# Which matrix products of an attention kernel are issued as four 32-column matmuls, and in what order two kinds of product follow each other

## The chip, the cores and the metric

The kernel runs on one core of a Trainium2 chip. The core has TensorE (PE in the profile, its weight loads PEld), VectorE (DVE), ScalarE (ACT), GpSimd (POOL) and SyncE (SP, which here issues the DMAs). The metric is the device time of one execution in microseconds.

## The reference

Two layers follow each other on x of shape 2 x 2048 x 256. The first is causal attention with 16 heads of 16 columns, the second a product with a 256 x 256 matrix after both sides were rounded to int8:

```python
x = _layernorm(x + attn(x, Wq, Wk, Wv, Wo))
x = _layernorm(x + int8_matmul(x, rhs))
# attn: Q, K, V = x Wq^T, x Wk^T, x Wv^T in 16 heads of 16
#   scores = 0.25 * Q K^T, -inf where the key lies behind the query
#   O = softmax(scores) V;  result O Wo^T
```

## The kernel before, in words

**Groups and steps.** Four heads are one group, so two batches of 16 heads make eight groups, 0 to 7. The 2048 queries of a group are four chunks of 512 columns, the keys 16 blocks of 128. A step (`STEPS`) is one chunk against one block of keys; by causality a group has 4 + 8 + 12 + 16 = 40 steps. In a chunk's last four steps the queries that lie ahead of the keys are left out, so the products there are 512, 384, 256 and 128 columns wide.

**What TensorE does in a step.** It makes the scores of the four heads, transposed (`ps_score`, issued in `product` at L687; keys stationary, 128 columns of them, queries moving). ScalarE takes the exponential of each (L926). There are three banks for scores, so the fourth product waits until the first exponential is done. At the end of the step comes the product of probabilities and values (`values`, L727, float32, as four matmuls with 32 stationary columns each), of the step two before.

**Row maxima, the items.** The exponential needs the maximum of each query's row ahead of it. For this the scores of the next group are also made the other way round, queries stationary, in 80 items per group (`ITEMS`): two heads, 128 queries, up to 512 keys. VectorE takes the maximum of an item's two banks (`ps_max`, L974); two items fit (`MAX_SLOTS`), so a third waits for VectorE. 32 items of a group lie on the diagonal: they are 128 to 512 columns wide, and a small matmul adds the mask to each bank (L704). The other 48 are all 512 wide. Once a chunk's items are done, TensorE turns its maxima (L712) and they go through ScalarE, GpSimd and DMA into extra rows of the next group's queries.

**Two forms of a product.** `product` issues it whole, as one matmul of 128 stationary columns (L685), or in quads, as four matmuls of 32 stationary columns that write 32 partitions each (L687). Before the change all scores and all items off the diagonal are in quads, except that the front part issues every item whole; items on the diagonal are whole everywhere. The values product always has 32 columns, turns and projections never.

**What sets the order.** PE runs its program in order. Which items stand behind which score product is fixed when the program is built: `quota` walks through the steps, counts TensorE columns (`at`), keeps a time at which each of the two item slots is free, and places an item after a score product when its slot is free and the pace allows it. When the next item is on the diagonal, it asks for both slots and places two items at once, charging `2 * FORM` columns for the two changes of form. It searches the largest pace with which all items fit. `STREAM` says which items run beside a group: for groups 0 to 5 the rest of this group's and the first of the next (80 items), for group 6 ("full") 110 items, for group 7 ("last") none; there the projection, the normalisations and the int8 product of finished chunks run instead.

**The front part** turns x and the weights, projects queries, keys and values (L610, L617, float32, whole) and puts the first items of group 0 between them (`FRONT_QUOTA`).

Of the kernel before, what the change touches and what calls it, by code (L numbers as in the profile page):

```python
# [26 lines left out]
P = 128  # L27
# [8 lines left out]
CH = 512  # L36
TPC = CH // P
# [4 lines left out]
MAX_SLOTS = 2  # L42
PAIR = 2
# [25 lines left out]
def build(nc, x, wq, wk, wv, wo, ffn, out):  # L69
# [8 lines left out]
    STACK = len(Q_TERMS) * DH  # L78
# [30 lines left out]
    QUADS = 4  # L109
    QW = P // QUADS  # L110

    LAG, BATCH = 2, 1
    FORM, LOAD, READ, READ_FROM = 230, 256, 2.5, 340

    def quota(stream):
# [3 lines left out]

        made = lambda m: PAIR * (max(ITEM_COLS[m] // PAIR, LOAD) + (P if masked(m) else 0))  # L120
        masked = lambda m: ITEMS[m][1] == ITEMS[m][0] // TPC
        read = lambda m: READ_FROM + READ * ITEM_COLS[m]

        def place(pace, early):
            at, done, free, seen, n, out = 0, 0, [0] * MAX_SLOTS, 0, 0, []
            for k, (c, kb) in enumerate(STEPS):
                out.append([])
                for j in range(HG):
                    at += max(CH - skip(c, kb), LOAD)
                    both = n + 1 < len(stream) and masked(stream[n][1])  # L130
                    if n < len(stream) and free[(n + both) % MAX_SLOTS] <= at + early and seen * pace <= at:
                        at += 2 * FORM * both
                        for n in range(n, n + 1 + both):
                            at = max(at, free[n % MAX_SLOTS]) + made(stream[n][1])
                            done = max(done, at) + read(stream[n][1])
                            free[n % MAX_SLOTS] = done
                            seen += read(stream[n][1])
                        n += 1
                    out[k].append(n)
                if k % BATCH == BATCH - 1:  # L140
                    at += sum(HG * (CH - skip(*STEPS[k - back])) for back in range(LAG, LAG + BATCH))
            return out if n == len(stream) else None
# [98 lines left out]
    with ExitStack() as ctx:  # L241
# [167 lines left out]
        with nc.Block() as block:  # L409
# [172 lines left out]
            def _(pe):  # L582
# [69 lines left out]
                def front():  # L652
# [7 lines left out]
                    for n in range(XCHUNKS):  # L660
                        for u in range(UNITS_X):
# [10 lines left out]
                            for m in range(done, FRONT_QUOTA[n][u]):  # L672
# [3 lines left out]
                                item(0, 0, m, quads=False)  # L676
# [4 lines left out]
                def product(bank, w, stack, moving, quads=True, stop=True):  # L681
# [9 lines left out]
                def item(q, p, n, quads=True):  # L691
# [7 lines left out]
                    for t in range(PAIR):  # L699
                        bank, j = ps_max[:, n % MAX_SLOTS * PAIR + t, :], h * PAIR + t  # L700
                        m = product(bank, w, QS[0:STACK, p, i // TPC, j, i % TPC * P:i % TPC * P + P],
                                    KS[0:STACK, p, b, j, 0:w], quads and not diag, stop=not diag)
# [28 lines left out]
                def group(q, p):  # L731
# [4 lines left out]
                    for k, (c, kb) in enumerate(STEPS):  # L736
# [5 lines left out]
                        for j in range(HG):  # L742
# [4 lines left out]
                                    QS[0:KROWS, p, c, j, s:CH]).then_inc(s_st, 1)  # L747
# [562 lines left out]
```

## Time and profile before

| | |
|---|---|
| median of 3 runs | 1058.02 us (1057.57 to 1058.78) |
| the profiled execution | 1058.02 us, its span 1056.3 us |
| PE busy | 979.4 us, 93% of the span |
| DVE busy | 819.4 us, 78% |
| ACT busy | 706.4 us, 67% |
| POOL busy | 263.0 us, 25% |
| mean granted TensorE clock | 0.985 |

Busy time of PE has to be read with care: matmuls are pipelined, and the end of each is modelled, so two that follow at once overlap in the profile. What a product costs is read from the start of one to the start of the next. The same holds for ACT and DVE to a smaller degree: the printed mean of an instruction is longer than the distance at which they follow each other. A group of steps can be found in the trace by its repeated pattern; group 0 runs from 132.8 us, groups 1 to 5 start at 236.7, 340.7, 444.6, 548.5 and 652.4 (each counted from its first values product), group 6 at 756.5, and group 7 ends in the last values product at 1021.8.

### The profile page before, as it was taken

How to read it: one execution, taken by the hardware profiler on the slowest of the kernel's cores; microseconds unless marked ns; L12 is line 12 of the kernel's file. 1: busy time of each engine (PE TensorE's matmuls, PEld its weight loads, DVE VectorE, ACT ScalarE, POOL GpSimd, SP SyncE). 2: the span in 40 equal slices, each digit the busy share in tenths (PEclk: the TensorE clock that was granted, in tenths of full speed). 3: DMA queues.
4: the chain of work that ended last, by engine and by line, in shares of the span. 5: the costliest groups of instructions: out<-in, count | busy, mean ns of one | idle time of the engine just before them, and what ended most of it. 6: DMA issues, size and time to landing. Idle time of an engine off the chain costs nothing.

```text
span 1056.3 us, 29207 instructions
## 1 busy us (share of the span) xinstructions
PE 979.4 (93%) x12280; PEld 441.5 (42%) x12280; DVE 819.4 (78%) x1083; ACT 706.4 (67%) x1471; POOL 263.0 (25%) x435
## 2 busy tenths in 40 slices
PE   8999899999999999999999999999999788999962
PEld 5565444434434443444344434443433333434331
DVE  4566687787777878787878787878797896599797
ACT  3444487778777878787878777877756456677730
POOL 3534521121102120202020202020201102556544
PEclk9999999999999999999999999999999899999995
DMA  5667500012011201120112011200120600415501
GB/s 169 184 181 231 164 10 8 8 30 75 8 38 37 72 4 39 37 73 3 37 38 72 8 32 38 72 21 24 38 67 8 158 5 3 116 41 164 143 32 50
DMA packets 71815, 66.97 MB, mean 63 GB/s; under 512 B 15112, under 2 KB 65608, under 8 KB 71684
## 3 DMA queue, kind: packets, MB, share of 16 engines
q1 hardware_dynamic: 71684, 65.10, 22.1%
q8 instruction: 97, 1.59, 0.6%
q14 instruction: 34, 0.28, 0.1%
HBM read 43.25 MB, written 21.35 MB: 61 GB/s over the span
## 4 chain that ended last, share of the span: by engine, by line
PE 73%; DVE 14%; ACT 6%; DMA 2%; issue 2%; POOL 1%; SPq 1%; POOLq 0%; DVEq 0%; ACTq 0%
PE ps_acc L727 20%; PE ps_score L687 18%; PE ps_max L687 14%; DVE block_max L974 9%; PE ps_max L685 8%; ACT PR L926 5%; PE ps_score L610 5%; PE ps_score L617 2%; PE ps_max L704 2%; PE ps_max L801 1%; DMA end_slots<-heads_out 1%; DVE stats L1088 1%; DMA V<-heads_out 1%; PE ps_acc L591 1%; DMA PR<-in_L_attn_Wk 1%
## 5 line engine op out<-in xcount | busy, mean ns | idle before, releaser
L974 DVE TENSOR_REDUCE block_max<-ps_max 128x2 f32<-128x1024 f32 (+3 forms) x640 | 652.0, 1061 | 183.2 <-PE ps_max L704 118.5
L926 ACT ACTIVATE PR<-ps_score 128x512 f32<-128x512 f32 (+3 forms) x1280 | 616.6, 536 | 216.0 <-PE ps_score L687 201.7
L687 PE MATMUL ps_score<-QS,KS 99*32 99x512 bf16 (+3 forms) x5120 | 393.3, 351 | 23.0 <-ACT PR L926 15.5
L727 PE MATMUL ps_acc<-PR,VG 128*32 128x512 f32 (+3 forms) x2560 | 294.1, 533 | 0.0
L687 PEld LDWEIGHTS ps_score<-QS,KS 99*32 99x32 bf16 x5120 | 134.1, 95 | 255.6 <-ACT PR L926 129.6
L687 PE MATMUL ps_max<-KS,QS 96*32 96x512 bf16 x2880 | 221.5, 381 | 18.7 <-DVE block_max L974 16.2
L1196 POOL TENSOR_SCALAR_AFFINE_SELECT PR<-PR 128x512 f32<-128x512 f32 x128 | 81.1, 634 | 312.9 <-ACT PR L926 312.0
L685 PE MATMUL ps_max<-KS,QS 96*128 96x512 bf16 (+3 forms) x560 | 130.8, 310 | 2.5 <-issue 1.8
L687 PEld LDWEIGHTS ps_max<-KS,QS 96*32 96x32 bf16 x2880 | 68.3, 96 | 126.7 <-DVE block_max L974 74.3
L704 PE MATMUL ps_max<-mask_q,ident_b 128*128 128x128 bf16 x512 | 98.5, 220 | 0.0
L727 PEld LDWEIGHTS ps_acc<-PR,VG 128*32 128x32 f32 x2560 | 72.1, 110 | 46.5 <-issue 6.3
L685 PEld LDWEIGHTS ps_max<-KS,QS 96*128 96x128 bf16 x560 | 53.9, 98 | 73.9 <-issue 32.4
L1204 POOL CAST max_parts<-neg_max 16x128 bf16<-16x128 f32 (+1 forms) x31 | 8.8, 283 | 269.0 <-ACT neg_max L909 267.6
L610 PE MATMUL ps_score<-PR,wT 128*128 128x512 f32 x128 | 60.3, 597 | 0.7 <-ACT neg_max L888 0.7
L1183 POOL TENSOR_TENSOR end_slots<-PR,end_slots 128x512 bf16<-128x512 f32 x32 | 37.0, 1155 | 63.6 <-ACT end_slots L875 63.6
L704 PEld LDWEIGHTS ps_max<-mask_q,ident_b 128*128 128x128 bf16 x512 | 50.4, 98 | 2.5 <-issue 2.3
L870 ACT CAST end_slots<-ps_score 128x512 bf16<-128x512 f32 x32 | 18.8, 586 | 45.3 <-PE ps_score L610 45.3
L610 PEld LDWEIGHTS ps_score<-PR,wT 128*128 128x128 f32 x128 | 23.3, 190 | 20.7 <-issue 17.9
L1188 POOL COPY VG<-V 128x256 f32<-128x256 f32 x32 | 12.6, 394 | 74.7 <-PE ps_acc L727 74.4
L617 PE MATMUL ps_score<-wT,PR 128*128 128x256 f32 x128 | 30.1, 380 | 0.0
L1023 DVE TENSOR_TENSOR PR<-ps_score,end_slots 128x512 f32<-128x512 f32 x32 | 21.8, 683 | 8.0 <-ACT end_slots L870 7.0
L914 ACT COPY accS<-ps_acc 128x512 f32<-128x512 f32 x32 | 19.4, 606 | 10.8 <-PE ps_acc L727 10.8
(124 smaller groups left out, 506.7 us busy)
## 6 DMA issues: line engine op xcount, KB each, us to landing
QS<-qparts SPq DMA_DIRECT2D x192, 64.0 KB, 2.3
KS<-kparts SPq DMA_DIRECT2D x192, 64.0 KB, 2.4
qparts<-end_slots SPq DMA_DIRECT2D x16, 384.0 KB, 5.0
kparts<-end_slots SPq DMA_DIRECT2D x16, 384.0 KB, 5.4
PR<-in_L_attn_x SPq DMA_DIRECT2D x8, 512.0 KB, 4.3
heads_out<-accS SPq DMA_DIRECT2D x124, 32.0 KB
end_slots<-in_L_attn_x SPq DMA_DIRECT2D x4, 512.0 KB, 10.1
out_y<-end_slots SPq DMA_DIRECT2D x8, 256.0 KB, 2.1
```

What stands on the lines that cost most here:

```text
L610: m = pe.matmul(bank, wT[:, w, mh, nh * P:nh * P + P], xT[:, n % 2, mh, :], start=mh == 0, stop=mh == HALVES - 1)
L617: m = pe.matmul(bank[:, t * D:t * D + D], xT[:, n % 2, mh, tile * P:tile * P + P], wT[:, 2, mh, :], start=mh == 0, stop=mh == HALVES - 1)
L685: return pe.matmul(bank[:, 0:w], stack, moving, start=True, stop=stop)
L687: m = pe.matmul(bank[t * QW:t * QW + QW, 0:w], stack[:, t * QW:t * QW + QW], moving, start=True, stop=stop)
L704: m = pe.matmul(bank[:, w - P:w], ident_b[:, :], mask_q[:, :], start=False, stop=True)
L727: m = pe.matmul(ps_acc[EYE * j:EYE * j + EYE, s:CH], VG[:, kb, j, :], PR[:, k % 4, j, 0:CH - s], start=kb == 0, stop=k == LAST[c])
L914: act.copy(accS[:, c % 2, :], ps_acc[:, :]).then_inc(s_accS, 1)
L926: act.activation(PR[:, k % 4, j, 0:w], ps_score[:, score_slot(pos), 0:w], ACT.Exp, scale=SCALE).then_inc(s_exp, 1)
L974: dve.tensor_reduce(block_max[:, h * PAIR:h * PAIR + PAIR, i, b], ps_max[:, slot_at:slot_at + PAIR, 0:w], AX.X, ALU.max).then_inc(s_reduce ...
L1023: dve.tensor_tensor(rest[:, q % RESTS, :], ps_score[:, u % 3, :], parts[:, n % 2, u, 0, :], ALU.subtract)\
L1183: pool.tensor_tensor(parts[:, n % 2, u, 2, :], rest[:, q % RESTS, :], parts[:, n % 2, u, 1, :], ALU.subtract).then_inc(part3, 1)
L1196: pool.affine_select(out=block, in_=block, compare_op=ALU.is_ge, fill=0.0, base=0, pattern=[[0, HG], [1, P]], channel_multiplier=-1).then_ ...
```

## The change

A product goes in quads only when it is at least `WIDE` = 384 columns wide and does not lie on the diagonal (`in_quads`). So scores of 256 and 128 columns are issued whole (16 + 16 per group), and items off the diagonal, all 512 wide, go in quads in the front part too. `quota` no longer places two diagonal items at once: each is placed alone, as soon as one slot is free. It charges `FORM` columns, now 288 and not 230, wherever two products in a row differ in form, also for scores and at the end of a step.

```diff
--- before.py
+++ after.py
@@ -106,38 +106,39 @@
         full=[(0, n) for n in range(AHEAD, NI)] + [(1, n) for n in range(NI)],
         last=[])
 
-    QUADS = 4
+    QUADS, WIDE = 4, 384
     QW = P // QUADS
+    in_quads = lambda w, diag=False: w >= WIDE and not diag
 
     LAG, BATCH = 2, 1
-    FORM, LOAD, READ, READ_FROM = 230, 256, 2.5, 340
+    FORM, LOAD, READ, READ_FROM = 288, 256, 2.5, 340
 
     def quota(stream):
 
 
 
-
-        made = lambda m: PAIR * (max(ITEM_COLS[m] // PAIR, LOAD) + (P if masked(m) else 0))
-        masked = lambda m: ITEMS[m][1] == ITEMS[m][0] // TPC
+        made = lambda m: PAIR * (max(ITEM_COLS[m] // PAIR, LOAD) + (P if ITEMS[m][1] == ITEMS[m][0] // TPC else 0))
         read = lambda m: READ_FROM + READ * ITEM_COLS[m]
 
         def place(pace, early):
-            at, done, free, seen, n, out = 0, 0, [0] * MAX_SLOTS, 0, 0, []
+            at, done, free, seen, n, out, quads = 0, 0, [0] * MAX_SLOTS, 0, 0, [], True
             for k, (c, kb) in enumerate(STEPS):
                 out.append([])
                 for j in range(HG):
-                    at += max(CH - skip(c, kb), LOAD)
-                    both = n + 1 < len(stream) and masked(stream[n][1])
-                    if n < len(stream) and free[(n + both) % MAX_SLOTS] <= at + early and seen * pace <= at:
-                        at += 2 * FORM * both
-                        for n in range(n, n + 1 + both):
-                            at = max(at, free[n % MAX_SLOTS]) + made(stream[n][1])
-                            done = max(done, at) + read(stream[n][1])
-                            free[n % MAX_SLOTS] = done
-                            seen += read(stream[n][1])
+                    at += max(CH - skip(c, kb), LOAD) + FORM * (quads != in_quads(CH - skip(c, kb)))
+                    quads = in_quads(CH - skip(c, kb))
+                    if n < len(stream) and free[n % MAX_SLOTS] <= at + early and seen * pace <= at:
+                        i, b, w, _ = ITEMS[stream[n][1]]
+                        at = max(at, free[n % MAX_SLOTS]) + made(stream[n][1]) + FORM * (quads != in_quads(w, b == i // TPC))
+                        quads = in_quads(w, b == i // TPC)
+                        done = max(done, at) + read(stream[n][1])
+                        free[n % MAX_SLOTS] = done
+                        seen += read(stream[n][1])
                         n += 1
                     out[k].append(n)
                 if k % BATCH == BATCH - 1:
+                    at += FORM * (not quads)
+                    quads = True
                     at += sum(HG * (CH - skip(*STEPS[k - back])) for back in range(LAG, LAG + BATCH))
             return out if n == len(stream) else None
 
@@ -673,12 +674,12 @@
                                 if m == 0:
                                     pe.wait_ge(ready, 2)
                                     pe.wait_ge(f_copied, 2)
-                                item(0, 0, m, quads=False)
+                                item(0, 0, m)
                             done = FRONT_QUOTA[n][u]
                         if n == FRONT_TURN:
                             turn_first_maxima()
 
-                def product(bank, w, stack, moving, quads=True, stop=True):
+                def product(bank, w, stack, moving, quads, stop=True):
 
 
                     if not quads:
@@ -688,7 +689,7 @@
                                       start=True, stop=stop)
                     return m
 
-                def item(q, p, n, quads=True):
+                def item(q, p, n):
 
                     i, b, w, h = ITEMS[n]
                     if n in FIRST_ITEM:
@@ -699,7 +700,7 @@
                     for t in range(PAIR):
                         bank, j = ps_max[:, n % MAX_SLOTS * PAIR + t, :], h * PAIR + t
                         m = product(bank, w, QS[0:STACK, p, i // TPC, j, i % TPC * P:i % TPC * P + P],
-                                    KS[0:STACK, p, b, j, 0:w], quads and not diag, stop=not diag)
+                                    KS[0:STACK, p, b, j, 0:w], in_quads(w, diag), stop=not diag)
                         if diag:
                             m = pe.matmul(bank[:, w - P:w], ident_b[:, :], mask_q[:, :], start=False, stop=True)
                     m.then_inc(s_piece, 1)
@@ -744,7 +745,7 @@
                             at_least(pe, s_exp, score_base(g) + pos - behind(pos) + 1)
                             bank = ps_score[:, score_slot(pos), :]
                             product(bank, CH - s, KS[:, p, kb // TPC, j, kb % TPC * P:kb % TPC * P + P],
-                                    QS[0:KROWS, p, c, j, s:CH]).then_inc(s_st, 1)
+                                    QS[0:KROWS, p, c, j, s:CH], in_quads(CH - s)).then_inc(s_st, 1)
                             while n < QUOTA[kind][k][j]:
                                 on, m = STREAM[kind][n]
                                 item(*groups[on], m)
```

The names in the rows below: `ps_score` are scores, `ps_max` items, `ps_acc` the values product; 32x512 is a matmul of 32 stationary and 512 moving columns, x4 four of them in a row. A line number of the changed kernel is one higher.

On PE, the third and fourth step of group 3, where the scores are 256 and then 128 wide. Before:

```order
L712 MATMUL ps_score<-ident,maxes 16x128
L687 MATMUL ps_score<-QS,KS 32x256 x8
L687 MATMUL ps_max<-KS,QS 32x512 x8
L687 MATMUL ps_score<-QS,KS 32x256 x8
L727 MATMUL ps_acc<-PR,VG 32x512 x4
L687 MATMUL ps_score<-QS,KS 32x128 x4
L687 MATMUL ps_max<-KS,QS 32x512 x8
L687 MATMUL ps_score<-QS,KS 32x128 x12
```

and now:

```order
L713 MATMUL ps_score<-ident,maxes 16x128
L686 MATMUL ps_score<-QS,KS 128x256 x2
L688 MATMUL ps_max<-KS,QS 32x512 x8
L686 MATMUL ps_score<-QS,KS 128x256 x2
L728 MATMUL ps_acc<-PR,VG 32x512 x4
L686 MATMUL ps_score<-QS,KS 128x128
L688 MATMUL ps_max<-KS,QS 32x512 x8
L686 MATMUL ps_score<-QS,KS 128x128 x2
L688 MATMUL ps_max<-KS,QS 32x512 x8
L686 MATMUL ps_score<-QS,KS 128x128
L728 MATMUL ps_acc<-PR,VG 32x384 x4
```

The scores there are now single matmuls, each run of them stands between matmuls of 32 columns, and one more item stands in the fourth step.

On PE, the 21st step of group 3, where several diagonal items stand close together (of the changed kernel the first two thirds of the step). Before:

```order
L687 MATMUL ps_score<-QS,KS 32x512 x4
L685 MATMUL ps_max<-KS,QS 128x384
L704 MATMUL ps_max<-mask_q,ident_b 128x128
L685 MATMUL ps_max<-KS,QS 128x384
L704 MATMUL ps_max<-mask_q,ident_b 128x128
L685 MATMUL ps_max<-KS,QS 128x384
L704 MATMUL ps_max<-mask_q,ident_b 128x128
L685 MATMUL ps_max<-KS,QS 128x384
L704 MATMUL ps_max<-mask_q,ident_b 128x128
L687 MATMUL ps_score<-QS,KS 32x512 x12
L727 MATMUL ps_acc<-PR,VG 32x512 x4
```

and now:

```order
L688 MATMUL ps_score<-QS,KS 32x512 x4
L686 MATMUL ps_max<-KS,QS 128x128
L705 MATMUL ps_max<-mask_q,ident_b 128x128
L686 MATMUL ps_max<-KS,QS 128x128
L705 MATMUL ps_max<-mask_q,ident_b 128x128
L688 MATMUL ps_score<-QS,KS 32x512 x4
L686 MATMUL ps_max<-KS,QS 128x128
L705 MATMUL ps_max<-mask_q,ident_b 128x128
L686 MATMUL ps_max<-KS,QS 128x128
L705 MATMUL ps_max<-mask_q,ident_b 128x128
L688 MATMUL ps_score<-QS,KS 32x512 x4
```

Two items (four banks) stood together; now one item (two banks) stands between two score products.

On PE, the front part, between two projections. Before:

```order
L685 MATMUL ps_max<-KS,QS 128x512 x2
L617 MATMUL ps_score<-wT,PR 128x256 x4
L685 MATMUL ps_max<-KS,QS 128x512 x2
L617 MATMUL ps_score<-wT,PR 128x256 x4
L685 MATMUL ps_max<-KS,QS 128x512 x2
```

and now:

```order
L688 MATMUL ps_max<-KS,QS 32x512 x8
L618 MATMUL ps_score<-wT,PR 128x256 x4
L688 MATMUL ps_max<-KS,QS 32x512 x8
L618 MATMUL ps_score<-wT,PR 128x256 x4
L688 MATMUL ps_max<-KS,QS 32x512 x8
```

The items stand where they stood, in the other form.

Counted over the whole order of PE, a run of whole matmuls enclosed by matmuls of 32 columns (or the reverse) occurs so often:

| stretch | before | now |
|---|---|---|
| up to the first values product | 5 changes of form | 55 |
| each of groups 0 to 5 | 40 changes (20 runs of whole matmuls: 16 of diagonal items, 4 turns) | 98 (49 runs: 28 of diagonal items alone, 16 of narrow scores alone, 5 with a turn or mixed) |
| group 6 | 48 | 108 |
| group 7 | 100 | 94 |

## Rows read from the trace of the kernel before

**Rows 1.** The page, part 1: busy time of PE
```profile
PE 979.4 (93%) x12280; PEld 441.5 (42%) x12280; DVE 819.4 (78%) x1083; ACT 706.4 (67%) x1471; POOL 263.0 (25%) x435
```

**Rows 2.** The page, part 4: chain that ended last, by engine
```profile
PE 73%; DVE 14%; ACT 6%; DMA 2%; issue 2%; POOL 1%; SPq 1%; POOLq 0%; DVEq 0%; ACTq 0%
```

**Rows 3.** Busy time by stretch: two steady groups, then group 6
```profile
core 0: us, PE busy (x) PEld busy (x) DVE busy (x) ACT busy (x) POOL busy (x), PEclk, DMA share, GB/s
132.80:236.70 103.90, 101.78 (x1484) 44.04 (x1476) 82.29 (x85) 79.64 (x169) 16.82 (x37) 1.00 0.06 13
...
444.60:548.50 103.90, 101.78 (x1480) 44.08 (x1477) 82.06 (x85) 79.52 (x169) 17.03 (x37) 1.00 0.14 38
...
756.50:897.10 140.60, 123.83 (x1688) 48.16 (x1685) 115.48 (x123) 81.89 (x170) 18.20 (x36) 0.98 0.20 48
```

**Rows 4.** Timeline of PE in group 3: start, duration, line, matmuls
```profile
481.15 0.60 PE L687 MATMUL ps_score<-QS,KS 99*32 99x512 bf16 x8
481.68 0.39 PE L685 MATMUL ps_max<-KS,QS 96*128 96x512 bf16 x1
...
482.74 0.22 PE L704 MATMUL ps_max<-mask_q,ident_b 128*128 128x128 bf16 x1
482.89 0.62 PE L687 MATMUL ps_score<-QS,KS 99*32 99x512 bf16 x8
...
484.86 0.22 PE L685 MATMUL ps_max<-KS,QS 96*128 96x128 bf16 x1
484.92 0.22 PE L704 MATMUL ps_max<-mask_q,ident_b 128*128 128x128 bf16 x1
...
486.03 0.27 PE L685 MATMUL ps_max<-KS,QS 96*128 96x256 bf16 x1
486.14 0.22 PE L704 MATMUL ps_max<-mask_q,ident_b 128*128 128x128 bf16 x1
...
493.51 1.05 PE L727 MATMUL ps_acc<-PR,VG 128*32 128x512 f32 x8
494.37 0.30 PE L687 MATMUL ps_score<-QS,KS 99*32 99x256 bf16 x4
494.48 0.62 PE L687 MATMUL ps_max<-KS,QS 96*32 96x512 bf16 x8
494.92 0.53 PE L687 MATMUL ps_score<-QS,KS 99*32 99x256 bf16 x12
```

**Rows 5.** Timeline of PE in group 0, a 128-wide score product
```profile
133.68 0.23 PE L687 MATMUL ps_score<-QS,KS 99*32 99x128 bf16 x4
133.73 0.61 PE L687 MATMUL ps_max<-KS,QS 96*32 96x512 bf16 x8
```

**Rows 6.** Timeline of PE in group 3, four score products without items
```profile
500.67 1.60 PE L687 MATMUL ps_score<-QS,KS 99*32 99x512 bf16 x16
502.20 0.28 PE L685 MATMUL ps_max<-KS,QS 96*128 96x256 bf16 x1
```

**Rows 7.** VectorE maxima: their group (groups 0-5), six in a row
```profile
L974 DVE TENSOR_REDUCE block_max<-ps_max 128x2 f32<-128x1024 f32 (+2 forms) x481 | 490.0, 1062 | 128.5 <-PE ps_max L704 86.2 <-PE ps_max L687 39.2 <-issue 0.2
...
764.48 6.95 DVE L974 TENSOR_REDUCE block_max<-ps_max 128x2 f32<-128x1024 f32 x6 [0.39 <-PE ps_max L687]
```

**Rows 8.** Group 6: PE at its longest stall, a stretch behind
```profile
821.40 0.34 PE L687 MATMUL ps_score<-QS,KS 99*32 99x384 bf16 x4
824.92 1.05 PE L687 MATMUL ps_max<-KS,QS 96*32 96x512 bf16 x8 [3.18 <-DVE block_max L974]
...
824.00:826.00 2.00, 1.08 (x12) 0.52 (x16) 1.99 (x2) 0.00 (x0) 0.00 (x0) 0.50 0.26 70
```

**Rows 9.** Timeline of PE in the front part
```profile
117.39 1.88 PE L610 MATMUL ps_score<-PR,wT 128*128 128x512 f32 x4
119.11 0.60 PE L685 MATMUL ps_max<-KS,QS 96*128 96x512 bf16 x2
119.54 1.89 PE L617 MATMUL ps_score<-wT,PR 128*128 128x256 f32 x8
```


## Predicted before the changed kernel was run

> **What bounds the kernel now.** I read the busy times first: PE 93% of the span, DVE 78%, ACT 67% [rows 1]. The chain that ended last runs through PE for 73%, DVE for 14% [rows 2]. Then a table by stretch: each of the groups 0 to 5 takes 103.9 to 104.1 us, group 6 140.6 us, with DVE busy 82.1 us in a steady group and 115.5 us in group 6 [rows 3]. So PE bounds the steady groups and DVE group 6. How full PE is must be worked out from start to start.
>
> One full-width product takes 0.22 us in either form: two score products in quads and then a change of form take 481.68 - 481.15 = 0.53 us, and two item products in quads 494.92 - 494.48 = 0.44 us [rows 4]. A 256-wide product takes 0.11 us in quads (494.37 to 494.48) and 0.11 whole (486.03 to 486.14). A 128-wide one takes 0.06 whole (484.86 to 484.92) [rows 4] and 0.05 in quads (133.68 to 133.73) [rows 5]. A full values product takes 0.86 us (493.51 to 494.37) [rows 4].
>
> A change of form is visible too. From quads to whole: 0.53 us where two products cost 0.43 to 0.44, so 0.10. From whole to quads: the mask matmul at 482.74 is followed after 0.15 us, though another 128-wide whole matmul follows after 0.06, so 0.09 [rows 4]. A way there and back costs 0.19 us.
>
> The work of a steady group, by these: 224 products of 512 columns (112 scores, 96 of items in quads, 16 on the diagonal) at 0.218 are 48.8 us; 32 of 384 at 0.165 (three quarters of a full one) 5.3; 32 of 256 at 0.115 3.7; 32 of 128 and 64 masks at 0.059 5.7; values products 28 full ones at 0.86 and 4 of each shorter width, in proportion, 29.3; turns 0.4 (an estimate). That is 93.2 us. Twenty ways there and back add 3.8, so 97.0. The group takes 104.0, so PE waits about 7.0 us in it. Those waits are short. One kind is for ACT: four score products without an item between them take 502.20 - 500.67 = 1.53 us where 0.98 with the change of form would do [rows 6]. The other is for DVE, whose maxima of full items follow each other at (6.95 - 1.22) / 5 = 1.15 us [rows 7], 1.22 being the last one's own length.
>
> **The change part by part.**
>
> *Narrow scores whole.* It removes matmul instructions, but no time on PE: 0.11 against 0.11 and 0.05 against 0.06. ACT reads the same banks. What it adds is changes of form, because the values product at the end of each step is always in 32 columns and the off-diagonal items between the scores are in quads. The order has 16 runs of narrow scores alone in a steady group and one more in a run with a turn: 17 ways there and back, 17 x 0.19 = 3.2 us.
>
> *Diagonal items one by one.* They were 16 runs of two, now 28 runs alone and a few merged with narrow scores: 12 more, 12 x 0.19 = 2.3 us. In return the items are more even for DVE. It stood idle 128.5 us before its maxima in six groups, 86.2 of them until a mask matmul [rows 7], which is the pairs' doing at least in part. But in a steady group DVE has some 20 us to spare, so its idle time costs nothing there; only PE's waits for it do. Both parts together are 58 changes, 29 ways there and back, 5.5 us.
>
> What becomes of the 7.0 us of waits? PE gets slower by 5.5 and ACT and DVE don't, which shortens waits for them; more even diagonal items shorten them too. Against that the order now has steps with one item next to steps with four (the 21st and 22nd of group 3), and DVE needs 4 x 0.61 to 4 x 1.15 us for four. I take 1 us less in waits. The bounds: all 7.0 gone gives 102.5 (1.5 us less than before), none gone 109.5, and with as much again of new waits as a third of the old ones 112. The value I take, 104.0 + 5.5 - 1.0 = 108.5, is nearest to what the rows price. Six groups: 6 x 4.5 = +27 us.
>
> *Front part.* Its items stand between projections, which are whole. A projection of 4 matmuls starts at 117.39, the item at 119.11 after 4 x 0.43, the next projection 0.43 after it: PE is without a gap [rows 9], so a change of form has no cover. Up to the first values product the order has 50 more changes, 25 ways there and back: +4.8 us. That whole to quads behind a float32 matmul costs the same is shown by no row; bounds 0 and 7.
>
> *Group 6.* DVE bounds it, so 60 more changes on PE (5.7 us) are covered by PE's own waits: PE's products there take 93.2 us and some 12 for the 30 items more (22 pairs of full products at 0.44, 8 diagonal items at 0.3), and 48 changes 4.6, so 110 of 140.6. DVE is busy 115.5 of 140.6 [rows 3]; the rest is its idle time at the ends, where no items stand, and between. Singly placed diagonal items should close some of these gaps. There is also one long stall: PE stands still from the end of the score product of 821.40 to 824.92, waiting for DVE, and behind it the granted clock is 0.50, that is 1.2 GHz, and the following products take twice their time [rows 8]. DVE's other work at that place stays, so the stall stays in my estimate. I take -4 us; bounds -14 (DVE without gaps between items, and the clock never lowered) and +6 (all changes on the path).
>
> *Group 7.* Six changes fewer, -0.6 us. The planner's new constants act only through the order. The turns of maxima shift by at most one step; their DMAs have three steps or more to land, so nothing waits.
>
> The sum: 27 + 4.8 - 4 - 0.6 = +27.2 us on the profiled execution's 1058.0, which is also the median of the runs: 1085.
>
> A rule of the Trainium skill speaks for the change. "TensorE: Matmul & The Clock Gate", in the section on the 56 ns gap, says that matmuls never start less than about 25 ns apart, however narrow. By that a 128-wide product in quads takes at least 100 ns, and issuing it whole saves 0.04 us in each of 128 products, an estimate of 5 us, and the sum would be 1080. The row shows four such matmuls in 0.05 us [rows 5], so the measurement decides against it here.
>
> **The rivals.**
>
> *The changes fall into waits.* PE stops in front of a score or an item for ACT or DVE anyway; where a change of form stands there, it costs nothing. For it: 7.0 us of waits per group, some of them in the narrow steps. Against: at 0.5 us each, as in rows 6, 7.0 us are some 14 places in a steady group, against 98 changes of form. If the steady groups lose only 2 us each: 12 + 4.8 - 4 - 0.6 = +12, 1070. Chance 0.18.
>
> *Faster: the pairs were what made PE wait.* A pair is placed only when the later slot comes free, it keeps DVE idle until its masks are in, then floods it, and PE stops at the next item. Taken apart, the waits go. All gone gives -1.5 us per steady group and up to -14 in group 6: -9 + 4.8 - 14 - 0.6 = -19, 1039. It decides once more than 5.5 of the 7.0 us go. Against it: the waits of rows 6 are for ACT, which pairs don't touch. Chance 0.09, most of it nearer to 1050.
>
> *New waits.* Steps with a single item run at ACT's pace, those with four at DVE's. 112 us per steady group, nothing gained in group 6: 48 + 5 + 0 = +53, 1111. For it: four diagonal items follow within one step twice. Against it: a step's DVE work is still 2 us on average of 2.6. Chance 0.12.
>
> **How the numbers follow.** Forecast 0.57, its own range 1075 to 1096; the rivals 0.18, 0.09, 0.12; the rest, 0.04, lies at no change. What a measurement can't tell from no change is 0.2%, 2 us. Faster by more 0.09, within 0.03, slower 0.88. The range that holds 8 in 10 reaches down into the first rival and up towards the last: 1065 to 1103.
>
> **What would show it.** In the profile after: steady groups of about 108.5 us, of equal length; the front up to the first values product longer by 4.8; group 6 a little shorter than 140.6. A narrow score whole must follow a values product after 0.10 more than one in quads did, and take no less time. ACT and DVE have the same busy time. The forecast is wrong if steady groups stay at 104 or below (waits gone), if a change between a float32 projection and quads costs nothing, or if group 6 grows.

## The result and the profile after

The changed kernel takes 1074.24 us, median of four runs (1073.15 to 1074.58), the one before 1057.8 (1056.65 to 1058.78). The ratio is 1.0154, with the 95% interval 1.0137 to 1.0172: 16.4 us slower.

The profiled execution of the changed kernel took 1081.2 us, 7 more than its median. Its mean granted clock was 0.978, that of the four others 0.985 to 0.988; in its trace the TensorE clock stood at its lower level for 10 us behind the front part. Where that matters below it is said. First the page: the busy times, and the chain that ended last, by engine.

```profile
PE 1014.5 (94%) x11656; PEld 416.3 (39%) x11656; DVE 826.0 (77%) x1083; ACT 716.4 (66%) x1471; POOL 264.0 (24%) x435
...
PE 81%; DVE 10%; ACT 4%; DMA 2%; issue 1%; SPq 1%; POOL 1%; POOLq 0%; DVEq 0%; ACTq 0%
```

Against [rows 1] and [rows 2] PE's busy time rises from 979.4 to 1014.5 us and its share of the chain from 73 to 81%, DVE's falls from 14 to 10%, ACT's from 6 to 4%. Fewer matmul records (11656 for 12280) come with more time. Next the table by stretch: start and end of each in us, its length, then busy time and count of PE, PEld, DVE, ACT and POOL, the granted clock, and the DMA share. The stretches are groups 0, 3, 6 and 7.

```profile
140.80:248.80 108.00, 106.89 (x1381) 40.56 (x1380) 82.97 (x85) 80.75 (x168) 16.07 (x34) 0.98 0.05 12
...
461.70:568.20 106.50, 105.38 (x1383) 40.61 (x1382) 83.29 (x85) 80.95 (x170) 17.16 (x37) 1.00 0.14 37
781.10:919.10 138.00, 125.75 (x1592) 46.72 (x1591) 115.68 (x123) 83.69 (x169) 18.17 (x36) 0.99 0.19 48
919.10:1045.00 125.90, 114.76 (x1054) 50.62 (x1057) 102.48 (x278) 84.25 (x180) 70.74 (x101) 0.97 0.38 102
```

Group 3 now takes 106.5 us where it took 103.9, and DVE and ACT have about the busy time they had [rows 3]. Groups 1, 2, 4 and 5 are as long as group 3 to 0.1 us. Group 0 shows 108.0, with the clock at 0.98. Group 6 went from 140.6 to 138.0, group 7 from 124.7 to 125.9. The timeline of PE at the start of group 3 (start, duration, line, operation) shows what a narrow score costs now:

```profile
461.41 0.39 PE L686 MATMUL ps_score<-QS,KS 99*128 99x256 bf16 x2
461.73 1.06 PE L728 MATMUL ps_acc<-PR,VG 128*32 128x512 f32 x8
462.73 0.23 PE L686 MATMUL ps_score<-QS,KS 99*128 99x128 bf16 x1
462.89 0.61 PE L688 MATMUL ps_max<-KS,QS 96*32 96x512 bf16 x8
463.43 0.28 PE L686 MATMUL ps_score<-QS,KS 99*128 99x128 bf16 x2
```

The two 256-wide scores at 461.41 take 0.32 us until the values product, 0.23 and one change of form of 0.09. The 128-wide one at 462.73 takes 0.16, 0.06 and 0.10. The values product takes 1.00 us until the whole matmul behind it starts, where it took 0.86 until a product in quads [rows 4]. The matmuls themselves cost what they did; each change costs 0.09 to 0.14 us in these rows.

The same accounting as in the prediction, from start to start, for a steady group: 93.2 us of products as before, 98 changes at 0.095 us 9.3, together 102.5. The group takes 106.4 to 106.5 us, so PE waits 3.9 us where it waited 7.0. DVE's group of maxima, for groups 0 to 5:

```profile
L975 DVE TENSOR_REDUCE block_max<-ps_max 128x2 f32<-128x1024 f32 (+2 forms) x481 | 496.4, 1063 | 139.2 <-PE ps_max L688 77.4 <-PE ps_max L705 57.2 <-issue 0.2
```

Its idle time is 139.2 us for 128.5 [rows 7], but only 57.2 of it ends with a mask matmul, where 86.2 did.

The front part, again the timeline of PE, up to the first score product of group 0:

```profile
123.46 0.61 PE L688 MATMUL ps_max<-KS,QS 96*32 96x512 bf16 x8
124.00 1.98 PE L611 MATMUL ps_score<-PR,wT 128*128 128x512 f32 x4
125.92 0.61 PE L688 MATMUL ps_max<-KS,QS 96*32 96x512 bf16 x8
126.47 1.99 PE L618 MATMUL ps_score<-wT,PR 128*128 128x256 f32 x8
...
132.75 0.40 PE L688 MATMUL ps_score<-QS,KS 99*32 99x512 bf16 x4 [1.27 <-POOL KS L1277]
```

and that first score product in the kernel before:

```profile
125.72 0.40 PE L687 MATMUL ps_score<-QS,KS 99*32 99x512 bf16 x4 [1.69 <-POOL KS L1276]
```

It starts 7.03 us later. Not all of this is the front items': the first of them already starts 0.54 us later, and the wait for GpSimd in front of the score is 0.4 us shorter. These are the first and the last item in this form, before:

```profile
49.40 0.59 PE L685 MATMUL ps_max<-KS,QS 96*128 96x512 bf16 x2 [1.83 <-issue]
...
123.43 0.60 PE L685 MATMUL ps_max<-KS,QS 96*128 96x512 bf16 x2
```

and now:

```profile
49.94 0.61 PE L688 MATMUL ps_max<-KS,QS 96*32 96x512 bf16 x8 [1.66 <-issue]
...
130.86 0.61 PE L688 MATMUL ps_max<-KS,QS 96*32 96x512 bf16 x8
```

They are 74.03 us apart before and 80.92 now. So the front items' form costs PE 6.9 us, of which 0.4 falls into the wait: 6.5 us at the first score product.

From an item in the front (two products) 0.54 us passes until the next projection (it was 0.43), and a projection that was 1.72 us [rows 9] now lasts 1.92 (124.00 to 125.92). That is 0.31 us for each way there and back, not 0.19, in each of the places where a projection stands between two such items. The time at the projection has two parts, the change behind it and a longer first matmul. In narrow windows on the timeline the single records can be seen, here the weight load (PEld) and the first two of the four matmuls of that projection:

```profile
124.00 0.19 PEld L611 LDWEIGHTS ps_score<-PR,wT 128*128 128x128 f32 x1 [0.42 <-issue]
...
124.00 0.70 PE L611 MATMUL ps_score<-PR,wT 128*128 128x512 f32 x1
...
124.54 0.59 PE L611 MATMUL ps_score<-PR,wT 128*128 128x512 f32 x1
```

and the weight load of the projection at 117.39 in the kernel before:

```profile
117.18 0.19 PEld L610 LDWEIGHTS ps_score<-PR,wT 128*128 128x128 f32 x1
```

The first matmul lasts 0.11 us longer than the next, and its weight load starts only with it, at 124.00, behind 0.42 us in which no load ran. Before the change the load started at 117.18, 0.21 us ahead of its matmul. A load of bf16 weights has a mean of 95 to 98 ns in the groups of both pages, this one takes 190. So a change of form also keeps a weight load from being done ahead of time, and for float32 weights that shows as 0.1 us more. That it is the load's length that makes the difference is read from these records and was not tried apart.

Last, the stretch behind the front part in the profiled execution:

```profile
134.00:144.00 10.00, 10.00 (x72) 2.36 (x64) 4.91 (x6) 5.13 (x13) 3.26 (x7) 0.51 0.26 71
```

The clock is 0.51, 1.2 GHz, for 10 us, behind a PE wait of 1.27 us for GpSimd. In the kernel before it is at this level for 3.4 us at the same place. The difference, 6.8 us at half speed, is worth at most 3.4 us of the profiled execution, an estimate. The rows give 2.6: from the first score product to the start of group 0 it takes 8.05 us where it took 7.08, and group 0 takes 108.0 where groups 1 to 5 take 106.4 to 106.5. Whether the change makes it more likely can't be said from single executions: in the kernels below with a whole front the lower level comes there for 3 or 10 us or not at all.

### The profile page after: what moved, and what is told of

The parts are those of the page before. It is cut to its first block, busy times and chain, and to the rows that moved or that the text cites. A ratio compares the mean times of both kernels' runs of the same rounds, so it can differ in the third digit from the quotient of the medians.

```text
span 1079.5 us, 27959 instructions
## 1 busy us (share of the span) xinstructions
PE 1014.5 (94%) x11656; PEld 416.3 (39%) x11656; DVE 826.0 (77%) x1083; ACT 716.4 (66%) x1471; POOL 264.0 (24%) x435
## 4 chain that ended last, share of the span: by engine, by line
PE 81%; DVE 10%; ACT 4%; DMA 2%; issue 1%; SPq 1%; POOL 1%; POOLq 0%; DVEq 0%; ACTq 0%
PE ps_acc L728 21%; PE ps_score L688 18%; PE ps_max L688 15%; PE ps_max L686 8%; DVE block_max L975 6%; PE ps_score L611 5%; ACT PR L927 3%; PE ps_score L686 3%; PE ps_max L705 3%; PE ps_score L618 3%; PE ps_max L802 2%; DMA end_slots<-heads_out 1%; PE ps_acc L592 1%; DVE stats L1089 1%; DMA row_sums<-accS 1%
## 5 line engine op out<-in xcount | busy, mean ns | idle before, releaser
L927 ACT ACTIVATE PR<-ps_score 128x512 f32<-128x512 f32 (+3 forms) x1280 | 628.1, 537 | 229.0 <-PE ps_score L688 142.4
L688 PE MATMUL ps_score<-QS,KS 99*32 99x512 bf16 (+1 forms) x4096 | 347.4, 377 | 12.8 <-ACT PR L927 10.6
L688 PE MATMUL ps_max<-KS,QS 96*32 96x512 bf16 x3072 | 236.1, 383 | 10.9 <-DVE block_max L975 8.5
L688 PEld LDWEIGHTS ps_score<-QS,KS 99*32 99x32 bf16 x4096 | 104.7, 95 | 202.4 <-ACT PR L927 94.4
L686 PE MATMUL ps_max<-KS,QS 96*128 96x384 bf16 (+3 forms) x512 | 128.8, 305 | 3.5 <-DVE block_max L975 2.8
L705 PE MATMUL ps_max<-mask_q,ident_b 128*128 128x128 bf16 x512 | 102.8, 221 | 0.0
L686 PEld LDWEIGHTS ps_max<-KS,QS 96*128 96x128 bf16 x512 | 48.9, 98 | 97.0 <-issue 45.2
L686 PE MATMUL ps_score<-QS,KS 99*128 99x256 bf16 (+1 forms) x256 | 54.7, 257 | 3.3 <-ACT PR L927 1.7
L686 PEld LDWEIGHTS ps_score<-QS,KS 99*128 99x128 bf16 x256 | 21.2, 98 | 84.0 <-ACT PR L927 70.6
L1205 POOL CAST max_parts<-neg_max 16x128 bf16<-16x128 f32 (+1 forms) x31 | 8.8, 285 | 127.4 <-ACT neg_max L910 125.8
```

The lines of the kernel that those rows point to most:

```text
L686: return pe.matmul(bank[:, 0:w], stack, moving, start=True, stop=stop)
L688: m = pe.matmul(bank[t * QW:t * QW + QW, 0:w], stack[:, t * QW:t * QW + QW], moving, start=True, stop=stop)
L705: m = pe.matmul(bank[:, w - P:w], ident_b[:, :], mask_q[:, :], start=False, stop=True)
L927: act.activation(PR[:, k % 4, j, 0:w], ps_score[:, score_slot(pos), 0:w], ACT.Exp, scale=SCALE).then_inc(s_exp, 1)
```

## The experiments

All eight ran beside the kernel before. "Steady group" is the length of one of groups 1 to 5; within a kernel they agree to 0.2 us, and the kernel before and the one with front items in quads, whose groups are the same, both show 103.9, which makes them a finer measure than the total, which the clock moves by some us. "Waits" is its length less 93.2 us of products and 0.095 us for each change of form, so it is worked out, not read.

### Narrow scores whole, alone

```diff
-                                    QS[0:KROWS, p, c, j, s:CH]).then_inc(s_st, 1)
+                                    QS[0:KROWS, p, c, j, s:CH], quads=CH - s >= 384).then_inc(s_st, 1)
```

> The kernel before, with one part of the change: scores of 256 and 128 columns whole, order and all else as before. The order then has 62 changes of form in a steady group, 22 more (11 ways there and back, at 0.19 us 2.1 us). Theory A (each change is paid in full, the waits stay at 7 us): steady groups 106.1 us, six of them +12.6 us, total about 1070. Theory B (PE stops for ACT in the narrow steps anyway, and changes there fall into these stops): steady groups 104.0 to 105.0, total 1059 to 1064. If narrow products in quads were dearer than whole ones: below 1057.8.

Measured: 1067.78 us against 1058.57, ratio 1.0097 (1.0074 to 1.0119). Group 3 by stretch:

```profile
449.70:555.40 105.70, 103.41 (x1381) 42.19 (x1380) 82.14 (x85) 79.55 (x168) 17.03 (x37) 1.00 0.14 38
```

105.7 us, 1.8 more than before, for 22 changes: 0.082 each. Of the 2.1 us of PE work only 0.3 fell into waits. Theory A holds, nearly; the waits of PE are mostly elsewhere than at the narrow scores. A narrow product in quads is not dearer than a whole one.

### Front items in quads, alone

```diff
-                                item(0, 0, m, quads=False)
+                                item(0, 0, m)
```

> The kernel before, with one part of the change: off-diagonal items of the front part in quads. 46 changes more up to the first values product, 23 ways there and back. At the price of the steady groups (0.19 us) +4.4 us, 1062. If a change from whole to quads costs more next to a float32 projection, as the changed kernel's front suggests (0.31 us there and back: projection 1.92 us where it was 1.72, items 0.54 where they were 0.43), +7.1 us, 1065. If the front had slack: 1058. Steady groups 104.0 in any case.

Measured: 1063.77 us against 1058.57, ratio 1.0051 (1.0032 to 1.007). Group 3:

```profile
451.80:555.70 103.90, 101.78 (x1480) 44.15 (x1477) 82.01 (x85) 79.47 (x169) 17.00 (x37) 1.00 0.14 36
```

The steady group is untouched. The 5.2 us lie between the two prices, and the interval (3.4 to 7.4) takes in both. The timeline decides for 0.31: here too, the first and the last front item in quads are 80.91 us apart (51.27 to 132.18), 6.9 more than before, and the wait behind them is 0.4 us shorter.

### The new order with the old forms

The changed kernel, but scores always in quads and front items whole:

```diff
-                                    KS[0:STACK, p, b, j, 0:w], in_quads(w, diag), stop=not diag)
+                                    KS[0:STACK, p, b, j, 0:w], not front and not diag, stop=not diag)
...
-                                    QS[0:KROWS, p, c, j, s:CH], in_quads(CH - s)).then_inc(s_st, 1)
+                                    QS[0:KROWS, p, c, j, s:CH], True).then_inc(s_st, 1)
```

> The changed kernel's order (diagonal items one by one) with the forms of before: all scores in quads, front items whole. 72 changes in a steady group, 32 more than before (16 ways there and back, 3.1 us). Theory A (the even order takes waits away, the waits fell because pairs went): the waits fall from 7 to about 4 us, steady groups 104.0, group 6 138, total 1056. Theory B (the order does nothing to the waits, they shrink only because changes fall into them): changes half absorbed, steady groups 105.5, total 1064. All paid: 107.1, 1073.

Measured: 1057.59 us against 1058.57, ratio 0.9993 (0.9972 to 1.0014). Groups 3 and 6:

```profile
449.20:553.60 104.40, 103.09 (x1482) 42.07 (x1479) 83.11 (x85) 80.96 (x169) 17.12 (x37) 1.00 0.15 39
762.30:899.60 137.30, 124.35 (x1692) 47.86 (x1689) 115.57 (x123) 83.75 (x170) 18.17 (x36) 0.99 0.21 49
```

The planner is the changed kernel's, so it still charges for narrow scores as if they were whole. 104.4 us with 72 changes, where 40 took 103.9: 3.0 us more PE work, 0.5 more time, so the waits fell by 2.5. Group 6 fell from 140.6 to 137.3. This is theory A, within half a us; half absorbed would have been 105.5.

### Diagonal items and masks in quads

The kernel before, with no change of form left but at the turns. Front items stay whole.

```diff
-                                    KS[0:STACK, p, b, j, 0:w], quads and not diag, stop=not diag)
-                        if diag:
+                                    KS[0:STACK, p, b, j, 0:w], quads, stop=not diag)
+                        if diag and not quads:
                             m = pe.matmul(bank[:, w - P:w], ident_b[:, :], mask_q[:, :], start=False, stop=True)
+                        if diag and quads:
+                            for z in range(QUADS):
+                                m = pe.matmul(bank[z * QW:z * QW + QW, w - P:w], ident_b[:, z * QW:z * QW + QW],
+                                              mask_q[:, :], start=False, stop=True)
```

> The kernel before, with diagonal items and their masks in quads too, outside the front part. 8 changes of form left in a steady group (the turns), 32 fewer, 16 ways there and back: 3.0 us less PE work. If changes of form are what PE pays, and four narrow matmuls take no more than one (0.06 us at 128 columns): steady groups 101 to 102.5, total 1040 to 1050. If matmuls can't start closer than 25 ns, a 128-wide product or mask in quads takes 0.10 instead of 0.06: 64 masks and 16 products are 3.3 us more, steady groups 104 to 105, total 1058 to 1064.

Measured: 1041.42 us against 1058.57, ratio 0.9842 (0.9821 to 0.9863). Group 3, and the timeline of PE at two 128-wide diagonal items:

```profile
437.90:539.30 101.40, 98.70 (x1865) 45.97 (x1861) 81.96 (x85) 79.54 (x170) 17.16 (x37) 1.00 0.16 40
...
444.85 0.23 PE L687 MATMUL ps_max<-KS,QS 96*32 96x128 bf16 x4
444.91 0.23 PE L707 MATMUL ps_max<-mask_q,ident_b 128*32 128x128 bf16 x4
444.97 0.23 PE L687 MATMUL ps_max<-KS,QS 96*32 96x128 bf16 x4
445.03 0.23 PE L707 MATMUL ps_max<-mask_q,ident_b 128*32 128x128 bf16 x4
445.09 0.23 PE L687 MATMUL ps_max<-KS,QS 96*32 96x128 bf16 x4
445.14 0.23 PE L707 MATMUL ps_max<-mask_q,ident_b 128*32 128x128 bf16 x4
445.20 0.23 PE L687 MATMUL ps_max<-KS,QS 96*32 96x128 bf16 x4
```

Seven products in a row, each of four matmuls, 128 columns wide, start 0.05 to 0.06 us apart: 15 ns a matmul on average. The floor of about 25 ns between starts that the Trainium skill gives ("TensorE: Matmul & The Clock Gate", the section on the 56 ns gap) does not show here, for matmuls of 32 stationary columns that write different partitions. The steady group is 101.4 us, 2.5 less for 32 changes fewer: 0.08 each.

### The same, with diagonal items placed one by one

The kernel above, and in the planner:

```diff
-                    both = n + 1 < len(stream) and masked(stream[n][1])
+                    both = 0
```

> All products of the groups in quads, masks included, and diagonal items placed one by one (the planner charges nothing for a change of form). 8 changes of form in a steady group, as in the kernel with diagonal items in quads and pairs (101.4 us per steady group, 8.1 us of it waits, 1041.4 us). Theory A (single placement itself takes waits away, as 7.5 to 4.9 us between the kernel before and the one with the new order and old forms suggests): waits 5 to 5.5 us, steady groups 98.5, group 6 about 136.5, total 1018 to 1026. Theory B (the waits shrank there only because PE had more changes of form to do): waits stay at 8, steady groups 101.4, total 1038 to 1042.

Measured: 1011.81 us against 1059.79, ratio 0.9553 (0.9536 to 0.957), below what either theory gave. Groups 3 and 6:

```profile
425.70:523.80 98.10, 96.77 (x1868) 44.81 (x1864) 82.59 (x84) 79.71 (x169) 17.05 (x36) 1.00 0.16 41
719.80:850.10 130.30, 119.28 (x2172) 50.13 (x2169) 115.90 (x124) 82.95 (x170) 18.10 (x36) 0.99 0.21 52
```

The steady group takes 98.1 us, 3.3 less than with pairs, at 8 changes in both. So taking the pairs apart takes waits away, whatever the forms; theory B is out. One thing goes with it: the kernel with pairs still charged `2 * FORM` for each pair, though there was no change of form left, and here nothing is charged. Group 6 takes 130.3 us (139.8 with pairs), a larger gain than theory A gave. DVE is busy 115.9 of it.

### The changed kernel with the front whole

```diff
-                                    KS[0:STACK, p, b, j, 0:w], in_quads(w, diag), stop=not diag)
+                                    KS[0:STACK, p, b, j, 0:w], not front and in_quads(w, diag), stop=not diag)
```

> The changed kernel with the front part's items whole, as they were before; all else as changed. If the front's part of the loss is 24 ways there and back at 0.30 us: 7 us less, 1067. If it is 0.19 us each: 1069.7. If the front's loss is mostly the lowered clock behind it: 1072 or more. Steady groups 106.4 in any case.

Measured: 1069.53 us against 1059.79, ratio 1.0102 (1.0074 to 1.013); the changed kernel had 1.0154. Group 3:

```profile
449.60:556.00 106.40, 105.28 (x1381) 40.55 (x1380) 83.19 (x85) 80.87 (x168) 17.06 (x37) 1.00 0.15 38
```

The difference of the ratios is 0.52%, 5.5 us, with intervals that again leave 4.5 and 7 open. In the profiled execution the first score product starts 8.3 us earlier than in the changed kernel's; but among the kernels with a whole front that start lies between 123.9 and 127.4 us, so one pair tells it to some 2 us only. The third theory, that the lowered clock makes most of the front's loss, gave 1072 or more; the interval ends at about 1073.5, so the total alone does not exclude it. The 6.9 us between the first and the last front item do: they lie ahead of the lowered clock.

This kernel also shows how far group 6 can be trusted. Its groups are issued by the same code in the same order as in the changed kernel, yet its group 6 took 140.8 us:

```profile
768.90:909.70 140.80, 128.54 (x1589) 47.20 (x1588) 115.78 (x123) 83.71 (x170) 18.15 (x36) 0.96 0.20 47
```

The changed kernel's took 138.0. The clock in it is 0.96 on average, for 0.99 there. Group 7 differs too, 123.6 for 126.0 us. So 2 to 3 us in group 6 or 7 of one execution can't be put down to the kernel.

### Single placement alone

The kernel before, forms as before, and in the planner:

```diff
-                    both = n + 1 < len(stream) and masked(stream[n][1])
+                    both = 0
```

> The kernel before with one edit: diagonal items are placed one by one, forms as before. Its items stand as in the kernel with all products in quads and single placement (steady group 98.1 us, waits 3.7); the changes of form are 72 instead of 8 in a steady group. Theory A (changes are paid in full at 0.098 us): 98.1 + 6.3 = 104.4 us, with some waits filled 103.5; group 6 134 to 137; total 1050 to 1058. Theory B (PE's waits fill completely, 3.7 us): 100.7, total 1035 to 1040. If the planner's charges in the changed kernel are what makes the even order: 104.4 or more, as with the new order and old forms, total 1058.

Measured: 1051.17 us (1044.93 to 1054.22) against 1058.82, ratio 0.9926 (0.9899 to 0.9953). Groups 3 and 6:

```profile
440.20:543.70 103.50, 102.40 (x1480) 41.96 (x1476) 83.31 (x84) 80.30 (x169) 17.10 (x37) 1.00 0.15 39
750.60:883.80 133.20, 124.04 (x1692) 47.54 (x1689) 116.21 (x124) 83.61 (x170) 18.24 (x36) 0.99 0.21 51
```

103.5 us with 72 changes. The same number of changes in the order of the changed planner, which charges for them and for narrow scores too (new order, old forms), takes 104.4. So pairs were a loss, and the changed planner's charges another of 0.9 us per steady group; in group 6 it is 133.2 for 137.3, one execution each. Even with all these charges taking the pairs apart cut the waits from 6.9 to 4.4, so at least 2.5 us of the 3.4 are the pairs' and not the charge's. The planner's charge makes it believe that PE is later than it is when it asks whether a slot is free and the pace allows an item; this is how the code reads, and which of the charges does it was not tried.

Where the waits went can be read from the trace. PE's idle time in groups 1 to 5 together, before scores and before items, in the kernel before:

```profile
L687 PE MATMUL ps_score<-QS,KS 99*32 99x512 bf16 (+3 forms) x3204 | 246.9, 350 | 7.1 <-ACT PR L926 2.8 <-ACT neg_max L909 0.3
L687 PE MATMUL ps_max<-KS,QS 96*32 96x512 bf16 x1920 | 147.3, 380 | 3.7 <-DVE block_max L974 2.5
```

and with single placement:

```profile
L687 PE MATMUL ps_score<-QS,KS 99*32 99x512 bf16 (+3 forms) x3200 | 248.9, 350 | 4.9 <-ACT PR L926 2.9 <-ACT neg_max L909 1.3
L687 PE MATMUL ps_max<-KS,QS 96*32 96x512 bf16 x1924 | 145.7, 379 | 0.4
```

Both fell. The modelled ends of matmuls hide a part of each wait, so the sizes are better read from start to start: what each product takes beyond the shortest distance of the same two products in groups 1 to 5. By that a steady group of the kernel before spends 4.2 us before scores and 2.1 before items, with single placement 2.1 and 0.3. The two kernels with all items in quads give 4.2 and 3.0 with pairs, 2.5 and 1.1 without. So the stop at the next item, for DVE, is only about half of what the pairs cost; as much again was lost in front of score products.

### Single placement, all items in quads, narrow scores whole

The kernel of 1011.8 us, and:

```diff
-                                    QS[0:KROWS, p, c, j, s:CH]).then_inc(s_st, 1)
+                                    QS[0:KROWS, p, c, j, s:CH], quads=CH - s >= 384).then_inc(s_st, 1)
```

> All items in quads with single placement (98.1 us per steady group, 1011.8 us), and the narrow scores whole as in the changed kernel: 42 changes of form in a steady group instead of 8, 34 more, 3.3 us. Paid in full, since few waits are left: 101.2 to 101.4, total 1029 to 1033. If they fall into waits: 99.5, total 1018 to 1022. If narrow products in quads are the dearer ones when there are few waits: below 1011.

Measured: 1033.04 us against 1058.82, ratio 0.9756 (0.9742 to 0.9769). Group 3:

```profile
436.70:537.80 101.10, 99.90 (x1768) 43.30 (x1764) 82.92 (x84) 79.33 (x169) 17.11 (x36) 1.00 0.15 41
```

From start to start of the values products it is 101.2 us, for 98.1. That is 0.091 us for each of the 34 changes, nearly the full price.

## What follows from them together

| kernel | steady group, us | changes in it | waits, us | total, us |
|---|---|---|---|---|
| before | 103.9 | 40 | 6.9 | 1057.8 |
| narrow scores whole | 105.7 | 62 | 6.6 | 1067.8 |
| diagonal items in quads | 101.4 | 8 | 7.4 | 1041.4 |
| single placement | 103.5 | 72 | 3.5 | 1051.2 |
| new order, old forms | 104.4 | 72 | 4.4 | 1057.6 |
| changed kernel | 106.5 | 98 | 4.0 | 1074.2 |
| single, all items in quads | 98.1 | 8 | 4.1 | 1011.8 |
| the same, narrow scores whole | 101.2 | 42 | 4.0 | 1033.0 |

Five pairs of kernels whose order is the same and whose forms differ give the price of a change as it reaches the time: (105.7 - 103.9) / 22, (103.9 - 101.4) / 32, (103.5 - 98.1) / 64, (106.5 - 104.4) / 26, (101.2 - 98.1) / 34, that is 0.082, 0.078, 0.084, 0.081, 0.091 us. The bare price was 0.095. So the waits swallow little of it, whether there are 7 us of them or 4. The waits fall into two classes: 6.6 to 7.4 us with pairs, 3.5 to 4.4 without. Within one order they fall by up to 0.8 us as the changes go up; that is the part of the changes that falls into waits.

The steady group of the changed kernel is 2.6 us longer: +1.8 to 2.1 for narrow scores, -0.4 for taking pairs apart (-3.4 of waits, +3.0 of changes), +0.9 for the planner's charges. Six groups are some 15 us and the front 6.5, 22 together. Group 6 is 2.6 us shorter and group 7 1.2 longer in the profiled executions, which is within what one program shows there. The profiled executions differ by 23.2 us, and these parts with the 2.6 us of lowered clock account for that; the medians differ by 16.4. The other executions of the changed kernel had the higher mean clock given above and were 7 us shorter. They left no trace, so which stretch lost less in them stays open.

## Why the prediction came out as it did

**What bounds it.** PE in the steady groups: shown. Every form change removed or added moved the steady group by 0.08 to 0.09 us, and DVE's busy time stayed at 82 to 83 us. DVE in group 6 is borne out in part: it is busy 115.5 to 116.3 us in every kernel, and a change of form there reaches the time with less than half its price (below).

**The price of a change of form.** 0.19 us there and back, read from four rows: the experiments give 0.16 to 0.18 as it reaches the time. Right in the steady groups.

**Narrow scores.** 3.2 us per group were forecast for the 17 runs that stand apart in the new order; 2.1 were measured against the new order with old forms (26 changes, and the forecast put 34 there). The decomposition was off: some narrow runs join a turn or a diagonal item, so the change is shared. The sum of both parts, 29 ways there and back, was counted right.

**Waits.** This term was mis-sized. I took 1 us less in waits per steady group and measured some 3. The row that held the answer was there: 86.2 us of DVE's idle time until a mask matmul [rows 7]. I called it harmless because DVE has 20 us to spare, and priced a gain only as a leftover. But a pair that waits until both slots come free, then fills both, makes PE stop at the next item behind it: DVE's spare time on average does not help at that place. Single placement took 3.4 us of PE's waits away with no product in another form, about half of it before items. The other half was before score products, which I had called waits "for ACT, which pairs don't touch". Why a pair costs there was not tried; that it leaves more score products in a row without an item between them, as in [rows 6], would fit. The steady group was forecast at 108.5 and is 106.5, which in six groups is 12 us. The measured 1074.2 lies just below the forecast's own range of 1075 to 1096.

**Front.** Forecast +4.8; PE pays 6.9 and the first score product is 6.5 later for it. The step that failed is the price from whole to quads and back next to a float32 matmul, which no row of the kernel before showed (it was bounded by 0 and 7): 0.31 us where 0.19 was taken.

**Group 6.** Forecast -4, found -2.6 in one pair of executions with 60 changes more. Since the same group takes 140.8 us in the changed kernel with the front whole, the gain may as well be nothing. That the changes are all covered there is doubtful: group 6 goes from 137.3 to 138.0 with 20 changes more at the same order, and from 130.3 to 133.2 with 80 more, some 0.035 us each; each is one execution. The long stall that the forecast kept is still there in the changed kernel:

```profile
849.75 0.61 PE L688 MATMUL ps_max<-KS,QS 96*32 96x512 bf16 x8 [2.77 <-DVE block_max L975]
```

The lowered clock behind it lasts 3.4 us here, 6.8 in the kernel before and 10 in the one with the front whole.

**Group 7.** -0.6 forecast, +1.2 found in one profiled execution each; the same group took 2.4 us less in the changed kernel with the front whole, so this decides nothing.

**The rivals.** Faster needed more than 5.5 of 7.0 us of waits to go; 3 went. Its mechanism, pairs, was the true one, and it took away 3 of the 7 us, not enough to decide. New waits did not appear. Changes that fall into waits: 0.01 to 0.02 us of each did.

## What to carry to other kernels

Count changes of form on TensorE as you count matmuls, and look for the form in which all neighbours can stand: here the small masked products in quads, which look wasteful, took 2.5 us per group off, and with single placement the kernel went from 1060 to 1012 us. A rule that bundles work to save a switch must be priced with the buffer it needs: a pair needs both slots, and that cost 3.4 us per steady group where the changes it saved were worth 3.0. Idle time of an engine with time to spare is harmless only if nobody waits for it next; look at who stops behind the burst.

## What the runs showed of the hardware

Four matmuls of 32 stationary and 128 moving columns, which write different partitions, take 0.06 us together, as long as one of 128 stationary columns, also seven products in a row. A change between the two forms costs 0.09 to 0.10 us of PE time between bf16 products (up to 0.14 behind a values product), and 0.1 us more where float32 weights (a load of 0.19 us) come next: 0.31 us there and back in the front part. Behind the front part the granted clock fell to 1.2 GHz for 3.4 us in one profiled execution and for 10 us in another, after PE waits of 1.7 and 1.3 us; in four kernels it did not fall there at all. The second of these took 7 us more than its kernel's median.
